# A tuned two-batch block on one core: the first batch's FFN and q, k, v put ahead of the second's, four maxima put between the last chunks' steps, squares and scaled inputs given to ScalarE

## The chip, the cores and the metric

The kernel runs on one core of a Trainium2 chip. The metric is device time in microseconds (us) of the whole program. Each time is one execution; the median of several is compared. The engines are PE (TensorE, matmuls and transposes), DVE (VectorE), ACT (ScalarE), POOL (GpSimd) and SP (SyncE, which issues most of the DMAs). Each engine runs its own instructions strictly in the order in which they are written and waits for the others through semaphores.

## The reference

`x` has 2 batches of 1024 tokens of width 128. Four blocks are added to it one after the other; each takes a layer norm (LN) of what came before:

```
x = x + mixer(LN(x))    # rmsnorm, in/gate projection, two depthwise convolutions, projections
x = x + ffn(LN(x))      # relu(h)^2, then a 512 -> 128 projection; ternary weights plus a low-rank part
x = x + attention(LN(x))# 16 heads of width 8, softmax over the 1024 tokens of the batch
x = x + ffn(LN(x))      # the same FFN again
```

The change concerns the first FFN and the LN, q, k and v of the attention, and the start of the attention itself.

## The kernel before

The 2048 tokens are four chunks of 512 (0 and 1 are the first batch, 2 and 3 the second). Everything is in fp32, and matmuls of fp32 show twice in the trace. The stages of the part in question, for a chunk `c`:

- `stats`, `norm` (DVE, lines 738 to 761; the root in between is ACT's, L520) make the LN: mean and variance of x, then two tiny instructions for scale and shift, then four `tensor_scalar` of 128x128 that write the scaled input `h`.
- `turn_h` (PE, L1060) transposes `h` into PSUM, `turn_copy` (ACT, L525) copies it out as `hT`.
- `fc` (PE, L1073): four matmuls of the FFN's first layer; `rectify` (ACT, L647): four Relu out of PSUM; `squares` (DVE, L916): four squares; `proj` (PE, L1083): the second layer, 16 products. `take_tokens` (DVE, L869) adds it to x.
- After another LN, `qk` (PE, L1073) makes q and k of a chunk, `v` (L1083) makes v. `first_parts` (ACT, L638) rounds q and k to a first part, `qkv_out` (DVE, L929) makes the rest, and adds the bias to v (L933). SP stores the parts to DRAM and loads them back in the attention's layout (`store_parts`, `load_q`, `load_k`).

The attention then needs, for every query, the maximum of its scores. That work comes in 256 units: PE makes a 128x1024 block of scores (L1298), DVE reduces it (L977, `unit_max`). The first 24 units run alone; from then on each of 128 steps has two units, four blocks of exponentials (PE L1316, ACT L707) and the products with v (PE L1349). Units 0 to 23 and the first steps use the first batch only.

The order of all this is written out by hand, engine by engine. In the kernel before, PE starts each FFN chunk before it has finished the one before it, DVE makes the squares of the next chunk before it takes the result of this one, and q, k, v of chunks 0 and 1 come between `fc(3)` and `proj(2)`. Units start after the v of chunk 3.

Of the kernel before, what the change touches and what calls it, by code (L numbers as in the profile page):

```python
# [16 lines left out]
F32R = mybir.dt.float32r  # L17
ALU = mybir.AluOpType
# [3 lines left out]
P = 128  # L22
# [85 lines left out]
E_LATE = E_EXP[NI - 2, (NU - HT * (NI - 1) - LEAD) // 2 + 1, LATE_HEADS[0]]  # L108
PROJECT_AT = (2, 3)
# [21 lines left out]
WIDE_QK = WIDE_F1 + KH * NCH  # L131
WIDE_F2 = WIDE_QK + 2 * NCH

# [8 lines left out]
def m_banks(slot):  # L142
    return MBANKS[slot % 2]


def build(nc, ins, out):
# [3 lines left out]
    with ctx:  # L150
# [142 lines left out]
        part0_ready = sem("part0_ready")  # L293
        scr_done = [sem(f"scr_done{i}") for i in range(2)]
# [22 lines left out]
        def _(sp):  # L317
# [24 lines left out]
            def store_parts(c):  # L342

                b, half = divmod(c, 2)
                for w, scr in ((0, q_scr[:, b, half, :, :, :]), (1, k_scr[:, b, :, :, half, :])):
                    sp.wait_ge(wide_read, WIDE_QK + 2 * c + w + 1)
# [162 lines left out]
        def _(act):  # L509
# [12 lines left out]
            def turn_copy(i):  # L522
                c = i % NCH
                act.wait_ge(turn_mm, i + 1)
                act.activation(hT[:, c * CH:(c + 1) * CH], bank(i % 2), ACT.Copy).then_inc(turned, 1)  # L525
# [105 lines left out]
            def first_parts(c):  # L631

                for w in range(2):
                    i = WIDE_QK + 2 * c + w
                    act.wait_ge(wide_mm, i + 1)
                    if c >= 2:
                        act.wait_ge(scr_done[c % 2], STORED * (c // 2))
                    act.activation(qk_s[c % 2][:, w, 0, :].bitcast(F32R), bank(2 + i % 4), ACT.Identity,  # L638
# [10 lines left out]

            stds(1, 0)  # L650
# [5 lines left out]
            turn_copy(TURN_F1 + 2)  # L656
            stds(1, 3)
            rectify(1, WIDE_F1, 0)
            turn_copy(TURN_F1 + 3)
# [66 lines left out]
        def _(dve):  # L726
# [26 lines left out]
            def norm(f, c):  # L753
# [5 lines left out]
                                                 in1=small[:, f, 2, lo:hi], op0=ALU.mult, op1=ALU.mult))  # L759
                for i in range(lo, hi):  # L760
# [682 lines left out]
```

## Time and profile before

| | us |
|---|---|
| median of 3 runs (lowest, highest) | 534.73 (534.60, 534.86) |
| the profiled execution, its own time | 534.02 |
| its span, first to last instruction | 532.0 |

| engine | busy us | share of the span |
|---|---|---|
| PE | 499.4 | 94% |
| DVE | 443.0 | 83% |
| ACT | 352.0 | 66% |
| POOL | 69.7 | 13% |

The shares are means over stages with different limits. From 170 to 460 us both PE and DVE are nearly full with the steps; the part that is changed lies between about 89 and 163 us. A busy PE is not PE at its peak, since the ends of matmuls are modelled.

### The profile page before, as it was taken

The numbers are of one execution on the slowest core, as the hardware profiler recorded it, in microseconds if no ns is written. First come the engines' busy times: TensorE is split into PE (matmuls) and PEld (weight loads), VectorE is DVE, ScalarE is ACT, GpSimd is POOL, SyncE is SP. The second block draws the span as 40 slices with busy tenths as digits, with TensorE's granted clock in tenths as the row PEclk, the third lists the DMA queues.
The fourth block names the chain that finished last, engine by engine and source line by source line (L and its number), as shares of the span: only waits on it lengthen the run. The fifth ranks groups of instructions, "written<-read, shape, count | busy, mean of one in ns | idle before, by whom it ended". The sixth has DMA issues, their size and how long they took to land.

```text
span 532.0 us, 10257 instructions
## 1 busy us (share of the span) xinstructions
PE 499.4 (94%) x4110; PEld 228.9 (43%) x4110; DVE 443.0 (83%) x666; ACT 352.0 (66%) x679; POOL 69.7 (13%) x89
## 2 busy tenths in 40 slices
PE   3999998997899999999999999999999999998797
PEld 2454565774333333333333333333333333333476
DVE  5699249877997999999999999999999999912853
ACT  2736213343005888988888888888888888898431
POOL 4399930000010001001001000000000000000000
PEclk9999999999556999999999999999999999999999
DMA  8100000045300112002001101100200000000001
GB/s 213 36 2 2 1 9 1 1 174 196 106 1 1 42 42 75 9 1 61 24 1 47 38 2 35 48 2 22 62 2 2 2 2 3 1 1 2 0 21 60
DMA packets 14109, 17.96 MB, mean 34 GB/s; under 512 B 3599, under 2 KB 10174, under 8 KB 13550
## 3 DMA queue, kind: packets, MB, share of 16 engines
q1 hardware_dynamic: 13036, 16.58, 10.5%
q0 software_dynamic: 240, 0.46, 0.4%
q8 instruction: 32, 0.52, 0.4%
q10 hardware_dynamic: 786, 0.27, 0.2%
q14 instruction: 15, 0.12, 0.1%
HBM read 11.70 MB, written 5.24 MB: 32 GB/s over the span
## 4 chain that ended last, share of the span: by engine, by line
PE 82%; DVE 10%; ACT 4%; issue 1%; DMA 1%; SPq 0%; ACTq 0%
PE ps L1298 30%; PE ps L1349 26%; PE ps L1073 7%; PE ps L1083 6%; DVE mx L977 4%; PE ps L1316 2%; PE ps L1094 2%; DVE h L761 2%; PE ps L1119 1%; ACT gate L707 1%; PE ps L1105 1%; PE ps L1130 1%; DVE x L869 1%; PE ps L1060 1%; DVE st L738 1%
## 5 line engine op out<-in xcount | busy, mean ns | idle before, releaser
L977 DVE TENSOR_REDUCE mx<-ps 128x1 f32<-128x1024 f32 x256 | 311.7, 1224 | 14.8 <-PE ps L1298 11.6
L1298 PE MATMUL ps<-kt,qt 62*128 62x512 f32 x512 | 197.2, 469 | 6.3 <-DVE mx L977 4.7
L1316 PE MATMUL ps<-qt,kt 64*128 64x512 f32 x512 | 182.5, 450 | 1.4 <-ACT gate L707 1.3
L707 ACT ACTIVATE acc<-ps 128x512 f32<-128x512 f32 x256 | 138.3, 603 | 24.7 <-PE ps L1316 19.7
L707 ACT ACTIVATE gate<-ps 128x512 f32<-128x512 f32 x256 | 138.0, 603 | 15.2 <-PE ps L1316 9.9
L1298 PEld LDWEIGHTS ps<-kt,qt 62*128 62x128 f32 x512 | 81.4, 196 | 111.4 <-DVE mx L977 81.9
L1349 PE MATMUL ps<-gate,val 128*32 128x256 f32 (+1 forms) x976 | 81.2, 405 | 3.8 <-ACT gate L707 3.8
L1316 PEld LDWEIGHTS ps<-qt,kt 64*128 64x128 f32 x512 | 75.7, 186 | 12.7 <-ACT gate L707 5.4
L1349 PE MATMUL ps<-acc,val 128*32 128x256 f32 (+1 forms) x968 | 80.3, 403 | 0.9 <-ACT acc L707 0.9
L493 POOL TENSOR_TENSOR nm_s<-nm,nm_s 16x128 f32<-16x128 f32 x16 | 7.1, 447 | 266.8 <-ACTq L685 266.8
L1349 PEld LDWEIGHTS ps<-gate,val 128*32 128x32 f32 x976 | 19.3, 108 | 46.8 <-issue 24.8
L1349 PEld LDWEIGHTS ps<-acc,val 128*32 128x32 f32 x968 | 19.0, 108 | 45.0 <-ACT acc L707 23.7
L1083 PEld LDWEIGHTS ps<-wp_T,acc 128*128 128x128 f32 x256 | 29.4, 192 | 2.4 <-issue 2.1
L1073 PE MATMUL ps<-hT,fc_T 128*128 128x512 f32 x64 | 28.9, 595 | 0.8 <-issue 0.7
L1083 PE MATMUL ps<-wp_T,acc 128*128 128x128 f32 x256 | 29.6, 275 | 0.0
L869 DVE TENSOR_TENSOR x<-ps,x 128x512 f32<-128x512 f32 x12 | 8.3, 690 | 24.4 <-PE ps L1083 24.4
L453 POOL TENSOR_SCALAR xr<-x,xr_c,small 128x128 f32<-128x128 f32 x16 | 26.7, 1681 | 10.1 <-DVE small L821 10.1
L647 ACT ACTIVATE gate<-ps 128x512 f32<-128x512 f32 x32 | 18.0, 597 | 10.4 <-PE ps L1073 6.1
L916 DVE TENSOR_TENSOR acc<-gate 128x512 f32<-128x512 f32 x32 | 20.5, 684 | 3.0 <-ACT gate L647 3.0
L845 DVE SCALAR_TENSOR_TENSOR acc<-val,ksym,acc 128x512 f32<-128x512 f32 x32 | 21.6, 748 | 0.0
L525 ACT ACTIVATE hT<-ps 128x512 f32<-128x512 f32 x16 | 9.4, 598 | 16.9 <-PE ps L1060 16.9
L682 ACT ACTIVATE nm<-ps 16x128 f32<-16x128 f32 x16 | 4.3, 268 | 24.4 <-PE ps L1324 24.4
(179 smaller groups left out, 362.2 us busy)
## 6 DMA issues: line engine op xcount, KB each, us to landing
qt<-q_scr SPq DMA_DIRECT2D x64, 64.0 KB
kt<-k_scr SPq DMA_DIRECT2D x32, 128.0 KB
x<-in_L_attn_a_x SPq DMA_DIRECT2D x4, 256.0 KB, 5.3
q_scr<-attn SPq DMA_DIRECT2D x4, 256.0 KB, 2.2
k_scr<-attn SPq DMA_DIRECT2D x4, 256.0 KB, 2.6
q_scr<-gate SPq DMA_DIRECT2D x4, 256.0 KB, 2.3
k_scr<-gate SPq DMA_DIRECT2D x4, 256.0 KB, 2.6
qt<-nm_s SPq DMA_DIRECT2D x64, 4.0 KB
```

What stands on the lines that cost most here:

```text
L453: pool.tensor_scalar(xr[:, i, :], x[:, i, :], xr_c[:, i:i + 1], small[:, 0, 6, i:i + 1], ALU.mult, ALU.add).then_inc(xr_step, 1)
L647: act.activation(relu[:, n % NR, :], bank(2 + i % 4), ACT.Relu).then_inc(wide_read, 1)
L707: act.activation(pexp[step % NPB][:, j, :], bank(e_bank(slot)), ACT.Exp, scale=SCALE).then_inc(e_read, 1)
L845: ins = dve.scalar_tensor_tensor(out=dst, in0=src, scalar=ksym[:, k, j:j + 1], in1=dst, op0=ALU.mult, op1=ALU.add)
L869: dve.tensor_tensor(x[:, tiles, :].rearrange("p i d -> p (i d)"), bank(6 + tok[c] % 2), base[:, tiles, :].rearrange("p i d -> p (i d)"), A ...
L916: dve.tensor_tensor(r2_buf[:, c % 2, m, :], r, r, ALU.mult).then_inc(sq_ready, 1)
L977: dve.tensor_reduce(mx[:, item % 2, at:at + 1], pair(lo), AX.X, ALU.max).then_inc(m_read, 1)
L1073: mm = pe.matmul(bank(2 + i % 4), w, a, start=(k == 0), stop=(k == len(pairs) - 1))
L1083: mm = pe.matmul(bank(6 + i % 2)[:, t * P:(t + 1) * P], a, w, start=(k == 0), stop=(k == len(group) - 1))
L1298: mm = pe.matmul(bank(m_banks(M_UNIT[u])[keys]), qt[r][rows, half, jj, c * P:(c + 1) * P], kt[r][rows, jj, keys, :], start=True, stop=True)
L1316: pe.matmul(bank(e_bank(slot)), kt[r][rows, jj, s // TC, s % TC * P:(s % TC + 1) * P], qt[r][rows, half, jj, :], start=True, stop=True).th ...
L1349: mm = pe.matmul(bank(O_BANK)[VW * j:VW * (j + 1), cols], v4[n % NV][:, s, j, lo:lo + VW], pexp[step % NPB][:, j, cols], start=first and l ...
```

## The change

Five things are changed, all between the FFN's first chunk and unit 24.

- PE's order: `fc(0)`, `fc(1)`, then the projections of chunks 0 and 1 in one piece, then `fc(2)`, then q, k, v of chunks 0 and 1, then `fc(3)` and both other projections. Units 0 to 3 stand between the LN, q, k, v of chunks 2 and 3.
- ACT makes the squares of chunks 2 and 3 (`rectify_square`, Relu and Square in turn) and the scaled inputs `h` of the attention's LN for chunks 2 and 3 (`normed`).
- DVE loses those; its order becomes: both takes and LNs of the first batch, both `qkv_out`, then the second batch's with the maxima 0 to 3 between them.
- q and k of a chunk have banks of their own (`QK_BANKS`) and semaphores of their own. `fc(3)` waits until DVE has read q and k of chunks 0 and 1, since it uses the same banks.
- Some token products go to bank 1 (`tok_bank`), and the last transposes to bank 0 (`turn_bank`), so that units can have banks 4 to 7.

```diff
+AMONG = 4
+ON_ACT = ((2, 2), (2, 3))
+QK_BANKS = ((2, 3), (4, 5), (2, 3), (2, 3))
+def turn_bank(i):
+    return 0 if i == TURN_QKV + NCH - 1 else i % 2
+def tok_bank(i):
+    return 1 if i in (TOK_F1[3], TOK_V[2], TOK_V[3]) else 6 + i % 2
...
+            def rectify_square(c):
+                for m in range(KH + 1):
+                    if m < KH:
+                        n = KH * c + m
+                        act.wait_ge(wide_mm, WIDE_F1 + n + 1)
+                        act.wait_ge(sq_ready, n - NR + 1)
+                        act.activation(relu[:, n % NR, :], bank(2 + (WIDE_F1 + n) % 4), ACT.Relu).then_inc(wide_read, 1)
+                    if m:
+                        n = KH * c + m - 1
+                        act.wait_ge(wide_read, WIDE_F1 + n + 1)
...
+                        act.activation(r2_buf[:, c % 2, m - 1, :], relu[:, n % NR, :], ACT.Square).then_inc(sq_ready, 1)
+            def normed(f, c, k):
+                act.wait_ge(coef_ready, k)
+                for i in range(TC * c, TC * (c + 1)):
+                    ins = act.activation(h[:, i, :], x[:, i, :], ACT.Identity, scale=small[:, f, 2, i:i + 1],
+                                         bias=small[:, f, 3, i:i + 1])
+                ins.then_inc(xn_ready, 1)
...
             stds(2, 0)
-            rectify(2, WIDE_F1, 0)
+            stds(2, 1)
+            rectify_square(2)
             turn_copy(TURN_QKV)
-            stds(2, 1)
-            rectify(3, WIDE_F1, 0)
             turn_copy(TURN_QKV + 1)
             first_parts(0)
             first_parts(1)
+            rectify_square(3)
             stds(2, 2)
+            normed(2, 2, 1)
             turn_copy(TURN_QKV + 2)
             stds(2, 3)
+            normed(2, 3, 2)
             first_parts(2)
...
+            squares(0, WIDE_F1, TOK_F1)
+            norm(1, 3)
+            squares(1, WIDE_F1, TOK_F1)
+            take_normed(0)
+            take_normed(1)
+            qkv_out(0)
+            qkv_out(1)
+            take_normed(2)
+            unit_max(0)
+            take_normed(3)
+            unit_max(1)
+            qkv_out(2)
+            unit_max(2)
+            unit_max(3)
+            qkv_out(3)
+            for u in range(AMONG, NU):
...
             def qk(c):
                 pe.wait_ge(turned, TURN_QKV + c + 1)
+                pe.wait_ge(wide_read, WIDE_F1 + KH * (3 if c < 2 else 4))
+                if c == 3:
+                    pe.wait_ge(qk_read, 2 * c)
...
+            proj(0, 0, TOK_F1)
+            proj(1, 0, TOK_F1)
+            fc(2, TURN_F1, WIDE_F1)
+            turn_h(2, TURN_QKV)
+            turn_h(2, TURN_QKV + 1)
+            qk(0)
+            qk(1)
+            v(0)
+            v(1)
+            pe.wait_ge(qk_read, 4)
+            fc(3, TURN_F1, WIDE_F1)
+            proj(2, 0, TOK_F1)
+            proj(3, 0, TOK_F1)
+            turn_h(2, TURN_QKV + 2)
+            pe.wait_ge(tok_read, TOK_F1[2] + 1)
+            unit(0)
+            unit(1)
+            qk(2)
+            v(2)
+            unit(2)
+            turn_h(2, TURN_QKV + 3)
+            unit(3)
+            qk(3)
+            v(3)
```

PE's order before, from the second FFN chunk on (`fc_T` is the first layer, `wp_T` the second, `ident,h` a transpose of `h`, `att_T` q, k and v, `kt,qt` the units):

```order
L1073 MATMUL ps<-hT,fc_T 128x512 x4
L1083 MATMUL ps<-wp_T,acc 128x128 x16
L1060 MATMUL ps<-ident,h 128x128 x4
L1073 MATMUL ps<-hT,fc_T 128x512 x4
L1083 MATMUL ps<-wp_T,acc 128x128 x16
L1060 MATMUL ps<-ident,h 128x128 x4
L1073 MATMUL ps<-hT,fc_T 128x512 x4
L1060 MATMUL ps<-ident,h 128x128 x4
L1073 MATMUL ps<-hT,att_T 128x512 x2
L1083 MATMUL ps<-att_T,hT 128x128 x4
```

PE's order after the change, from the same place:

```order
L1117 MATMUL ps<-hT,fc_T 128x512 x4
L1104 MATMUL ps<-ident,h 128x128 x8
L1127 MATMUL ps<-wp_T,acc 128x128 x32
L1117 MATMUL ps<-hT,fc_T 128x512 x4
L1104 MATMUL ps<-ident,h 128x128 x8
L1298 MATMUL ps<-hT,att_T 128x512 x4
L1127 MATMUL ps<-att_T,hT 128x128 x8
L1117 MATMUL ps<-hT,fc_T 128x512 x4
L1127 MATMUL ps<-wp_T,acc 128x128 x32
```

Two transposes stand ahead of the first projection now, the first layer of chunk 3 has moved behind q, k, v of the first batch, and between the transposes of the attention's `h` and q there is no other PE work any more.

ACT's order before, from the Relu of chunk 2 to the first parts of q and k (`gate<-ps` is a Relu, `hT` a copy of the transposes, `small` a root):

```order
L647 ACTIVATE gate<-ps 128x512 x4
L525 ACTIVATE hT<-ps 128x512
L520 ACTIVATE small<-small 128x4
L647 ACTIVATE gate<-ps 128x512 x4
L525 ACTIVATE hT<-ps 128x512
L638 ACTIVATE attn<-ps,ob_T 128x512 x2
```

ACT's order after the change (`acc<-gate` is a Square, the second row of two roots belongs to the LNs of chunks 0 and 1):

```order
L531 ACTIVATE small<-small 128x4 x2
L667 ACTIVATE gate<-ps 128x512 x2
L674 ACTIVATE acc<-gate 128x512
L667 ACTIVATE gate<-ps 128x512
L674 ACTIVATE acc<-gate 128x512
L667 ACTIVATE gate<-ps 128x512
L674 ACTIVATE acc<-gate 128x512 x2
L536 ACTIVATE hT<-ps 128x512 x2
L648 ACTIVATE attn<-ps,ob_T 128x512 x2
```

Both roots now stand ahead of chunk 2's Relu, and four Relu and four Square stand ahead of the copy that q of chunk 0 needs; before, the copy of chunk 0 stood behind chunk 2's Relu alone.

DVE's order after the change, where the maxima have come in (`mx<-ps` is a maximum of a unit):

```order
L1000 TENSOR_REDUCE mx<-ps 128x1
L908 TENSOR_TENSOR x<-ps,x 128x512
L774 BN_STATS st<-x 128x6 x4
L779 BN_AGGR mv<-st 128x2 x4
L783 TENSOR_SCALAR small<-mv 128x4
L793 RECIPROCAL small<-small 128x4
L794 SCALAR_TENSOR_TENSOR small<-mv,small 128x4
L1000 TENSOR_REDUCE mx<-ps 128x1
L967 SCALAR_TENSOR_TENSOR attn<-ps,ob_T,attn 128x512 x2
L971 TENSOR_TENSOR us<-ps,bv_bc 128x512
L1000 TENSOR_REDUCE mx<-ps 128x1 x2
```

Before, no maximum stood ahead of the last `us<-ps,bv_bc`, and four `h<-x,small` followed each LN.

## Rows read from the trace of the kernel before

**Rows 1.** Stages: start:end, length, busy PE, PEld, DVE, ACT, POOL, granted clock, DMA, GB/s.

```profile
97.00:132.00 35.00, 31.53 (x184) 22.68 (x182) 27.17 (x84) 13.21 (x25) 0.00 (x0) 1.00 0.36 129
...
170.00:460.00 290.00, 284.83 (x2744) 107.56 (x2742) 279.98 (x247) 252.20 (x485) 12.33 (x23) 1.00 0.09 24
```

**Rows 2.** DVE in order of time: start, length, instruction, [idle before, releaser].

```profile
93.46 1.11 DVE L761 TENSOR_SCALAR h<-x,small 128x128 f32<-128x128 f32 x4
94.49 2.49 DVE L916 TENSOR_TENSOR acc<-gate 128x512 f32<-128x512 f32 x4
...
104.82 0.69 DVE L869 TENSOR_TENSOR x<-ps,x 128x512 f32<-128x512 f32 x1 [1.02 <-PE ps L1083]
...
106.87 0.17 DVE L747 TENSOR_SCALAR small<-mv 128x4 f32<-128x4 f32 x1
...
107.72 1.11 DVE L761 TENSOR_SCALAR h<-x,small 128x128 f32<-128x128 f32 x4
...
113.78 1.61 DVE L929 SCALAR_TENSOR_TENSOR gate<-ps,ob_T,gate 128x512 fp32r<-128x512 f32 x2 [0.41 <-ACT gate L638]
115.30 0.68 DVE L933 TENSOR_TENSOR us<-ps,bv_bc 128x512 f32<-128x512 f32 x1
...
132.87 7.39 DVE L977 TENSOR_REDUCE mx<-ps 128x1 f32<-128x1024 f32 x6 [1.00 <-PE ps L1298]
```

**Rows 3.** PE in order of time, from the first projection to the first units.

```profile
93.61 3.73 PE L1083 MATMUL ps<-wp_T,acc 128*128 128x128 f32 x32
...
105.06 3.60 PE L1073 MATMUL ps<-hT,fc_T 128*128 128x512 f32 x8
108.89 0.66 PE L1060 MATMUL ps<-ident,h 128*128 128x128 f32 x4 [0.23 <-DVE h L761]
109.38 1.88 PE L1073 MATMUL ps<-hT,att_T 128*128 128x512 f32 x4
111.10 1.05 PE L1083 MATMUL ps<-att_T,hT 128*128 128x128 f32 x8
...
114.60 7.31 PE L1083 MATMUL ps<-wp_T,acc 128*128 128x128 f32 x64
...
132.13 0.74 PE L1298 MATMUL ps<-kt,qt 62*128 62x512 f32 x4 [1.47 <-DVE us L933]
```

**Rows 4.** ACT in order of time, around the first parts of chunk 0.

```profile
107.18 1.55 ACT L647 ACTIVATE gate<-ps 128x512 f32<-128x512 f32 x3
...
110.02 0.59 ACT L525 ACTIVATE hT<-ps 128x512 f32<-128x512 f32 x1
110.50 1.49 ACT L638 ACTIVATE attn<-ps,ob_T 128x512 fp32r<-128x512 f32 x2
```

**Rows 5.** ACT by line and shape: count, busy us in all, mean ns.

```profile
L552 ACT ACTIVATE val<-ps,vcol 128x512 f32<-128x512 f32 x8 | 5.5, 688 | 3.3 <-PE ps L1073 3.2
...
L682 ACT ACTIVATE nm<-ps 16x128 f32<-16x128 f32 x16 | 4.3, 268 | 24.4 <-PE ps L1324 24.4
...
L595 ACT ACTIVATE attn<-xy 128x512 f32<-128x512 f32 x1 | 0.6, 631 | 0.0
```

**Rows 6.** SP's queue: the first load of k, issue time.

```profile
119.24 2.70 SPq L361 DMA_DIRECT2D kt<-k_scr  x4
```

**Rows 7.** As in Rows 1, around where the granted clock falls, and in the tail.

```profile
134.00:136.00 2.00, 1.45 (x4) 0.76 (x4) 2.00 (x3) 0.00 (x0) 0.00 (x0) 0.84 0.46 131
...
145.00:163.00 18.00, 16.71 (x32) 7.09 (x31) 16.88 (x15) 0.42 (x2) 1.66 (x2) 0.50 0.00 1
...
168.00:170.00 2.00, 2.00 (x14) 0.69 (x14) 1.21 (x2) 1.09 (x2) 0.00 (x0) 0.63 0.03 8
...
492.00:494.00 2.00, 0.63 (x4) 0.42 (x4) 0.96 (x3) 1.83 (x4) 0.00 (x0) 1.00 0.00 0
```

**Rows 8.** DVE in order of time, at the first steps of the attention.

```profile
163.43 1.23 DVE L977 TENSOR_REDUCE mx<-ps 128x1 f32<-128x1024 f32 x1 [0.30 <-PE ps L1298]
...
170.51 6.21 DVE L977 TENSOR_REDUCE mx<-ps 128x1 f32<-128x1024 f32 x5 [0.29 <-PE ps L1298]
```

More of the change, by code:

```diff
@@ L130 @@
 CONV_BANKS = (0, 1, 6, 7)
[L131 to L132 removed]
+WIDE_F2 = WIDE_F1 + KH * NCH
+QK_BANKS = ((2, 3), (4, 5), (2, 3), (2, 3))
 def e_bank(slot):
@@ L524, in turn_copy @@
                 act.wait_ge(turn_mm, i + 1)
-                act.activation(hT[:, c * CH:(c + 1) * CH], bank(i % 2), ACT.Copy).then_inc(turned, 1)
+                act.activation(hT[:, c * CH:(c + 1) * CH], bank(turn_bank(i)), ACT.Copy).then_inc(turned, 1)
             def ev(k, dst, src, func=ACT.Copy, **kw):
@@ L759, in norm @@
                                                  in1=small[:, f, 2, lo:hi], op0=ALU.mult, op1=ALU.mult))
+                if (f, c) in ON_ACT:
+                    dve.sem_inc(coef_ready, 1)
+                    return
                 for i in range(lo, hi):
@@ L951, in _ @@
             mix_stats(3)
-            squares(0, WIDE_F1, TOK_F1)
-            norm(1, 3)
-            for c in range(NCH):
-                if c + 1 < NCH:
-                    squares(c + 1, WIDE_F1, TOK_F1)
-                if c == 2:
-                    qkv_out(0)
-                    qkv_out(1)
-                take_tokens(TOK_F1, c)
-                dve.wait_ge(tok_read, TOK_F1[c] + 1)
-                chunk_stats(2, c)
-                norm(2, c)
-            qkv_out(2)
-            qkv_out(3)
             def unit_max(u):
@@ L1003, in projected, with take_normed @@
                 chunk_stats(3, c)
-            for u in range(NU):
+            def take_normed(c):
+                take_tokens(TOK_F1, c)
+                dve.wait_ge(tok_read, TOK_F1[c] + 1)
+                chunk_stats(2, c)
+                norm(2, c)
+            squares(0, WIDE_F1, TOK_F1)
[14 more added lines that the diff above has]
+            for u in range(AMONG, NU):
                 n, at = divmod(u, 2 * HT)
@@ L1078, in tokens @@
                 if i >= 2:
-                    pe.wait_ge(tok_read, i - 1)
+                    pe.wait_ge(tok_read, i if tok_bank(i) == tok_bank(i - 1) else i - 1)
                 for t in range(TC):
@@ L1301, in max_mm, with unit, loads @@
                     mm.then_inc(m_mm, 1)
+            def unit(u):
+                max_unit(u)
+                max_mm(u, 0)
+                max_mm(u, 1)
+            def loads(n):
+                return (n // NBUF + 1) * LOADS + 32
+            fc(0, TURN_F1, WIDE_F1)
+            turn_h(1, TURN_F1 + 1)
+            fc(1, TURN_F1, WIDE_F1)
+            turn_h(1, TURN_F1 + 2)
+            turn_h(1, TURN_F1 + 3)
+            proj(0, 0, TOK_F1)
[22 more added lines that the diff above has]
+            v(3)
             def e_free(slot):
@@ L1353, in pv @@
                     mm.then_inc(pv_mm, 1)
-            def loads(n):
-                return (n // NBUF + 1) * LOADS + 32
             def project(c):
@@ L1362, in project @@
                 tokens(TOK_AO[c], lambda t: [(h[:, TC * c + t, :], att_T[:, 3, :])])
-            pe.wait_ge(turned, TURN_QKV + NCH)
-            pe.wait_ge(wide_read, WIDE_QK + 2 * NCH)
-            pe.wait_ge(tok_read, TOK_V[-1] + 1)
-            for u in range(HT + LEAD):
+            for u in range(AMONG, HT + LEAD):
                 if u == HT + TURN_MAX_AT:
+                    pe.wait_ge(qk_read, 2 * NCH)
+                    pe.wait_ge(tok_read, TOK_V[-1] + 1)
                     turn_max(0)
-                max_unit(u)
-                max_mm(u, 0)
-                max_mm(u, 1)
+                unit(u)
             for hn in range(NI):
```

52 lines of the change are left out of this document (16 added, 36 removed).

## The prediction

> **What bounds the kernel now.** I read the views in this order: the stages, the chain that ended last, the instructions of DVE, PE and ACT in order of time around the change, then the granted clock. By the stages, PE is busy 31.5 and DVE 27.2 of the 35 us from 97 to 132, ACT only 13.2; from 170 on PE has 284.8 and DVE 280.0 of 290 us [rows 1]. So what the first FFN, q, k, v and the 24 leading units lose or gain is not made up later: the steps have no slack, and the end moves with the start of the units. I therefore take one meeting point, the moment when DVE can start unit 4 with all of chunk 3's q, k and v behind it. In the kernel before, DVE starts unit 0 at 132.87 and takes six maxima in 7.39 us, 1.23 each, so unit 4 starts at 137.8 [rows 2]. In the new order units 0 to 3 are done by then too, so the comparison is like for like.
>
> The chain through this stretch changes hands: a projection on PE, then DVE's add, statistics, root and scaling (from 104.82 to 107.72 + 1.11 = 108.83, 4.01 us in all, 2.22 of it up to the variance, 2.86 up to the scaling), then transposes, ACT's copy, q on PE, ACT's first part [rows 2 to 4]. The old order lays these chains beside the next chunk's FFN. I ask what the new order lays beside them.
>
> **The new order, step by step, on the clock of the old trace.** The prices below are from rows at full clock; what the clock does is the term after.
>
> 1. Up to DVE's second set of squares (94.49 + 2.49 = 97.0) nothing moves. But `proj(0)`, at 93.61 before, now stands behind the transposes of chunk 3, and their `h` is ready at 93.46 + 1.11 = 94.6 [rows 2, 3]. With 0.66 for them it starts at 95.2. Two projections in one piece take 7.31 [rows 3]: results at 99.0 and 102.5, PE free at 102.4.
> 2. DVE has chunk 0's `h` at 99.0 + 4.0 = 103.0, then chunk 1's variance at 105.2. ACT's root of chunk 1 (0.2) stands ahead of chunk 2's Relu, so these, whose input `fc(2)` gave from 103.4 on, start at 105.5.
> 3. ACT now has four Relu and four Square. Relu back to back take 1.55 for three, 0.52 each [rows 4]. A Square is not in the trace. The nearest row is a copy of the same shape out of SBUF, 0.63 alone [rows 5]; back to back that is about 0.53. Eight make 4.2: 109.7. Only then come the copies of the attention's transposes, which PE had ready at 106.3 and 107.6; the first is done at 110.3. PE has nothing else written ahead of q, so it stands from 107.6 to 110.3, DVE from 107.1 on.
> 4. q of chunk 0 from 110.3: ACT's first part starts 1.12 later (109.38 to 110.50) and takes 0.7 [rows 3, 4], DVE from 112.2. PE does q and k of both chunks, 4 x 0.86, and `v(0)`, 1.05: 114.85. DVE needs `v(0)` before chunk 1's parts: 0.68 and two parts in 1.61 give 117.1 [rows 2].
> 5. `fc(3)` waits for exactly that. 3.44 of it and 3.73 of `proj(2)` give 124.3 (chunk 2's squares were done long before). ACT's squares of chunk 3 end at 122.3 by the price of step 3, in time for `proj(3)`.
> 6. DVE takes chunk 2 at 124.3; scale and shift are ready at 127.2. ACT makes four scaled inputs. Nearest rows: 16x128 takes 0.27; a bias column lifts 0.60 to 0.69 at 512 columns, so 0.09 for each of two columns; 0.45 less the 0.08 that back to back saves is 0.37 [rows 4, 5]. Four make 1.5 against DVE's 1.11: 128.8. PE transposes, then makes unit 0 (0.74) [rows 3]: DVE starts the maximum at 130.1.
> 7. DVE's order puts that maximum ahead of the take of chunk 3, whose product is ready at 128. So chunk 3: 131.3 + 2.9 = 134.2, ACT's inputs by 135.8. Behind them stand the first parts of chunk 2, 2 x 0.69: 137.2. DVE meanwhile does the second maximum and waits; parts and v of chunk 2 until 138.7, maxima 2 and 3 until 141.2, parts and v of chunk 3 (2.3), whose products are there by then: 143.5.
>
> Unit 4 starts at 143.5 instead of 137.8: +5.7 us. SP has the same stores and loads in the same order. Its load of k ends 6.6 us after the last part of chunk 1 (119.24 + 2.70 against 113.78 + 1.61) [rows 2, 6]: now at 123.7, and unit 0 comes at 129.4, so even several us for the landing are covered. If that cover went, unit 0 would wait by as much. DVE does lose two sets of squares, 2 x 2.49, and two of `h`, 2 x 1.11, 7.2 in all [rows 2]; that work was taken from an engine that now stands still for longer than it saves.
>
> The unknown prices bound this term. With a Square at 0.50 and an input at 0.25 each (no cost for the columns) the same steps give +4.6; with 0.70 and 0.37, +6.4. I take 5.7.
>
> On the price of ScalarE the Trainium skill, "ScalarE: Activation LUTs", section "What ACT_TABLE_LOAD costs", gives 186 ns plus 0.833 ns a column, 93 ns more for each pointer operand, and 93 ns less back to back. By it an input is about 0.39 and a Square 0.52, both estimates, and the sum would be +5.9. The table loads of ACT stay as they were in the order.
>
> **The granted clock.** Before, it falls from 2.4 to 1.2 GHz inside 134 to 136 (mean 0.84), is 0.50 over 145 to 163 and comes back inside 168 to 170 [rows 7]. It fell after PE had gone thin: from 130.66 to 134.0 it had 0.74 us of work, then 1.45 in 2 us [rows 3, 7]. In the tail 0.63 of 2 us did not cost it [rows 7]. In the new order PE does only 0.88 us, all transposes, from 105.8 to 110.3, thinner and longer than where it fell. So I expect the clock at 1.2 GHz for the start of q, k, v. The 4.5 us of PE work in step 4 are dense, and it should come back within them or in `fc(3)`. Bounds: 0 if it doesn't fall, 4.5 if all of step 4 runs at half. Before, it took from 162 to 169 to come back, which is near the upper end, but on thinner work than these full 128-row products; I take half, 2.3. The later fall, in the leading units, I expect as before: those units leave PE as thin as they did. If it did not fall there, the four maxima from 163.43 to 170.51 would take 4 x 1.24 instead of 7.1: up to 2.1 us less [rows 8].
>
> Sum: 534.0 (the profiled execution's own time) + 5.7 + 2.3 = 542.0. That execution lay 0.7 under the median shown, so I keep the room above.
>
> **Rivals.**
>
> The clock holds at 110: the steps alone, 534.0 + 5.7 = 539.7, and 537.6 if it also holds into the attention. For it: the tail's thin 2 us. Against: the stretch here is twice as long. Chance 0.27.
>
> The clock stays at half until unit 0: `fc(3)` and `proj(2)` double as well, 7.2 more on top of 4.5: 551. For it: 34 us at half before. Against: that was thin work throughout. Chance 0.06.
>
> DVE is the bound and ACT has room: then taking 7.2 us off DVE is worth up to that, 534.0 - 7.2 = 526.8. For it: ACT is at 13.2 of 35 us and DVE at 27.2 [rows 1], and the projections that DVE waits for could come in time. It decides only if the copy for q of chunk 0 comes by about 105 instead of 110.3, that is, if ACT's two roots and eight instructions do not stand in its way; by ACT's order they do. The rule for it is in the Trainium skill, "Perfetto Trace Analysis", section "Optimizing Scalar/DVE Operations": with DVE saturated, handing work to Scalar may pay. Chance 0.08.
>
> The change doesn't do what it says, no difference: the waits moved, but a later stage takes them up. Rows 1 leave 5 us of PE idle in 290, spread over 128 steps. Chance 0.04.
>
> **How the numbers follow.** 0.55 for the forecast, 0.27, 0.06, 0.08 and 0.04 for the others. What a measurement of this kernel can tell from no change is about 0.2%, 1.1 us. Slower: 0.55 + 0.27 + 0.06 = 0.88; same 0.04; faster 0.08. The range goes from 534.0 + 4.6 - 2.1 = 536.5 to 534.0 + 6.4 + 4.5 + 0.7 = 545.6, rounded to 546; it holds the forecast and the first rival.
>
> **What would show it.** In the profile of the changed kernel: PE idle of 2 to 3 us before the first q, released by ACT's copy; DVE idle of about 5 us before chunk 0's second parts and of 6 before the take of chunk 2; a Square of 0.5 to 0.65 us; the first maximum with 2 to 3 us of idle before it and the take of chunk 3 behind it; unit 4's maximum 5 to 8 us later than before; a granted clock of 0.5 somewhere in 108 to 118. I am wrong if the first q starts before 107, if the maxima 0 to 3 stand in time that DVE had free anyway, or if the clock is at full through the leading units, which would show as maxima from the first steps on at 1.24 us without gaps.

## The result and the profile after

The changed kernel takes 540.91 us (median of 4, 540.25 to 544.62) against 534.80 for the kernel before on the same chip (534.60 to 535.28): ratio 1.013, 95% interval [1.009, 1.017]. It is slower by 6.1 us. The profiled execution is the one of 540.25 us, its span 538.4 us; 0.31 us of what it has more lies ahead of the stretch in question (the first squares start at 90.96 instead of 90.65).

The stages of the kernel after, as in [rows 1] (start:end, length, busy PE, PEld, DVE, ACT, POOL, clock, DMA, GB/s):

```profile
97.00:132.00 35.00, 29.78 (x176) 21.36 (x174) 15.72 (x53) 15.01 (x31) 0.00 (x0) 1.00 0.26 91
...
176.00:466.00 290.00, 284.83 (x2742) 107.78 (x2742) 279.66 (x247) 251.91 (x484) 12.37 (x23) 1.00 0.09 24
```

The steps, 6 us later, have the same 284.8 and 279.7 us of work in 290: what the stretch ahead of them lost is passed on. In the 35 us to 132 DVE has 15.7 us of work instead of 27.2, ACT 15.0 instead of 13.2, and PE less than before too, 29.8 instead of 31.5. DVE's freed time is not time gained; PE, whose work has to be done, got less of it done by 132.

PE of the kernel after, as in [rows 3] (start, length, instruction, [idle before, releaser]):

```profile
95.44 7.31 PE L1127 MATMUL ps<-wp_T,acc 128*128 128x128 f32 x64
...
106.02 0.60 PE L1104 MATMUL ps<-ident,h 128*128 128x128 f32 x4
...
110.15 3.70 PE L1298 MATMUL ps<-hT,att_T 128*128 128x512 f32 x8 [2.29 <-ACT hT L536]
...
116.84 3.70 PE L1117 MATMUL ps<-hT,fc_T 128*128 128x512 f32 x8 [1.21 <-DVE gate L967]
...
138.14 3.78 PE L1298 MATMUL ps<-hT,att_T 128*128 128x512 f32 x4
```

The first projection stands 1.8 us later than at 93.61, behind the transposes (1.5 without the 0.31); PE waits 2.29 us for ACT's copy ahead of the first q, and 1.21 us ahead of `fc(3)`. Before, the next chunk's FFN stood ahead of the transposes for q, and PE waited 0.23 us there [rows 3].

ACT of the kernel after, as in [rows 4, 5]:

```profile
105.38 0.21 ACT L531 ACTIVATE small<-small 128x4 f32<-128x4 f32 x1 [3.71 <-DVE small L783]
...
106.45 0.63 ACT L674 ACTIVATE acc<-gate 128x512 f32<-128x512 f32 x1
...
108.44 1.17 ACT L674 ACTIVATE acc<-gate 128x512 f32<-128x512 f32 x2
109.48 1.10 ACT L536 ACTIVATE hT<-ps 128x512 f32<-128x512 f32 x2
...
127.10 1.65 ACT L680 ACTIVATE h<-x,small 128x128 f32<-128x128 f32 x4 [0.50 <-DVEq L797]
```

From the root at 105.38 to the copies at 109.48 ACT never stands still: eight Relu and Square in turn. The transposes for the first copy were on PE at 106.02 and took 0.60, so that copy stands in ACT's queue for nearly 3 us with its input ready.

DVE of the kernel after, as in [rows 2]:

```profile
112.03 1.61 DVE L967 SCALAR_TENSOR_TENSOR attn<-ps,ob_T,attn 128x512 fp32r<-128x512 f32 x2 [4.88 <-ACT attn L648]
114.78 0.69 DVE L971 TENSOR_TENSOR us<-ps,bv_bc 128x512 f32<-128x512 f32 x1 [1.13 <-PE ps L1127]
...
124.15 0.69 DVE L908 TENSOR_TENSOR x<-ps,x 128x512 f32<-128x512 f32 x1 [6.77 <-PE ps L1127]
...
130.16 1.22 DVE L1000 TENSOR_REDUCE mx<-ps 128x1 f32<-128x1024 f32 x1 [3.15 <-PE ps L1321]
131.30 0.68 DVE L908 TENSOR_TENSOR x<-ps,x 128x512 f32<-128x512 f32 x1
...
140.97 0.75 DVE L967 SCALAR_TENSOR_TENSOR gate<-ps,ob_T,gate 128x512 fp32r<-128x512 f32 x1 [0.20 <-ACT gate L648]
142.68 0.75 DVE L967 SCALAR_TENSOR_TENSOR gate<-ps,ob_T,gate 128x512 fp32r<-128x512 f32 x1 [0.95 <-ACT gate L648]
...
143.94 2.35 DVE L1000 TENSOR_REDUCE mx<-ps 128x1 f32<-128x1024 f32 x2
```

The four long waits alone are 4.88 + 1.13 + 6.77 + 3.15 = 15.9 us. Unit 4 starts at 143.94, which is 52.98 after the first squares. In the kernel before (two rows of DVE there, the take of chunk 2 and unit 4) it starts at 137.67, and 137.67 - 90.65 = 47.02:

```profile
118.38 0.69 DVE L869 TENSOR_TENSOR x<-ps,x 128x512 f32<-128x512 f32 x1 [2.39 <-PE ps L1083]
...
137.67 1.23 DVE L977 TENSOR_REDUCE mx<-ps 128x1 f32<-128x1024 f32 x1
```

So +5.96. The rest of the program adds 0.1 to 0.2, of which more than all is at the first steps: their four maxima take 169.47 to 176.98, 7.5 us, against 7.1 [rows 8]. With the 0.31 ahead this makes the 6.4 us of span.

```profile
169.47 1.23 DVE L1000 TENSOR_REDUCE mx<-ps 128x1 f32<-128x1024 f32 x1 [0.30 <-PE ps L1321]
...
176.98 6.23 DVE L1000 TENSOR_REDUCE mx<-ps 128x1 f32<-128x1024 f32 x5 [0.74 <-PE ps L1321]
```

The granted clock after, as in [rows 7]:

```profile
104.00:132.00 28.00, 22.78 (x122) 15.07 (x120) 11.12 (x35) 14.65 (x29) 0.00 (x0) 1.00 0.32 113
...
134.00:136.00 2.00, 0.06 (x1) 0.06 (x1) 1.38 (x2) 1.76 (x5) 0.00 (x0) 0.90 0.00 0
136.00:142.00 6.00, 6.00 (x12) 2.95 (x13) 5.02 (x6) 2.37 (x5) 0.00 (x0) 0.50 0.47 175
142.00:144.00 2.00, 1.78 (x12) 1.23 (x11) 1.32 (x3) 0.64 (x1) 0.00 (x0) 0.89 0.68 262
...
146.00:176.00 30.00, 27.09 (x69) 11.46 (x69) 26.13 (x23) 5.85 (x11) 1.67 (x2) 0.50 0.13 34
```

It is at 2.4 GHz through the whole of q, k, v of the first batch, falls to 1.2 GHz inside 134 to 136, where PE had 0.06 us of work in 2 us, comes back for a moment at 142 to 146 and is at half through the units, as before. It falls at about the same time as before [rows 7], but here q and k of chunk 3 (138.14) are still to come. They take 3.78 us instead of 1.98, and DVE waits 0.20 and 0.95 us for their first parts.

### The profile page after: what moved, and what is told of

The parts are those of the page before. It is cut to its first block, busy times and chain, and to the rows that moved or that the text cites. A ratio compares the mean times of both kernels' runs of the same rounds, so it can differ in the third digit from the quotient of the medians.

```text
span 538.4 us, 10259 instructions
## 1 busy us (share of the span) xinstructions
PE 502.0 (93%) x4110; PEld 231.1 (43%) x4110; DVE 435.6 (81%) x650; ACT 359.5 (67%) x695; POOL 69.5 (13%) x89
## 4 chain that ended last, share of the span: by engine, by line
PE 78%; DVE 12%; ACT 6%; issue 2%; DMA 1%; SPq 0%; ACTq 0%; DVEq 0%
PE ps L1321 30%; PE ps L1412 25%; PE ps L1127 5%; PE ps L1117 5%; DVE mx L1000 4%; PE ps L1379 2%; PE ps L1138 2%; DVE h L800 2%; ACT gate L743 2%; DVE st L774 2%; PE ps L1298 1%; DVE x L908 1%; PE ps L1163 1%; PE ps L1149 1%; PE ps L1174 1%
## 5 line engine op out<-in xcount | busy, mean ns | idle before, releaser
L743 ACT ACTIVATE gate<-ps 128x512 f32<-128x512 f32 x256 | 138.0, 604 | 15.2 <-PE ps L1379 9.9
L531 ACT ACTIVATE small<-small 128x4 f32<-128x4 f32 x12 | 2.4, 204 | 26.5 <-DVE small L783 26.5
L657 ACT ACTIVATE gate<-ps 128x512 f32<-128x512 f32 x24 | 13.9, 597 | 9.1 <-PE ps L1117 6.1
L499 POOL COPY val<-us 128x256 f32<-128x256 f32 x8 | 3.1, 400 | 126.7 <-DVE us L971 73.2
L1117 PEld LDWEIGHTS ps<-hT,fc_T 128*128 128x128 f32 x64 | 11.5, 190 | 15.3 <-issue 11.9
```

Of the source, the lines that this page charges most:

```text
L657: act.activation(relu[:, n % NR, :], bank(2 + i % 4), ACT.Relu).then_inc(wide_read, 1)
L743: act.activation(pexp[step % NPB][:, j, :], bank(e_bank(slot)), ACT.Exp, scale=SCALE).then_inc(e_read, 1)
L1117: mm = pe.matmul(bank(2 + i % 4), w, a, start=(k == 0), stop=(k == len(pairs) - 1))
```

## The experiments

My theory: the loss is the written order (PE has nothing beside the first batch's chain), plus ACT's queue (squares ahead of the copy for q, scaled inputs dearer than DVE's), plus in some executions the clock. The rivals: ACT's queue is nearly all of it; the maxima in between are; or DVE's freed time is worth something after all. S is the start of the first squares; "unit 4" is its start minus S, the same meeting point in each profile (47.02 before, 52.98 after). Medians are compared with the kernel before on the same chip. The intervals of the runs that keep the changed order overlap with those of the changed kernel, so what a part of the change costs is read from one profile of each run, and not from its median; a second profile of the changed kernel has unit 4 at 53.03.

**Chunk 2's squares on DVE again, the rest as changed.**

```diff
-            rectify_square(2)
+            rectify(2, WIDE_F1, 0)
...
             take_normed(1)
+            squares(2, WIDE_F1, TOK_F1)
             qkv_out(0)
```

> The changed kernel, but DVE makes the squares of chunk 2 again, between its second LN and the parts of chunk 0, where it stands still for 4.9 us; ACT has four Relu alone ahead of the copies. Theory (the written order costs, and ACT's squares are one part of it): the copy that the first q waits for ends about 1.5 us earlier, the first q starts at about 108.7 instead of 110.2, unit 4 at about 142.5 instead of 143.9, the time is about 1.4 us under the changed kernel's 540.9: 539.5. Rival A (ScalarE's share is the whole cost, the order is harmless): 3 us or more come back, 538 or less. Rival C (the clock alone makes the difference): no change, 540.9.

540.06 us (4) against 535.73, ratio 1.0097 [1.0058, 1.0135]. Unit 4 at 51.30: 1.7 less than in the changed kernel. S is at 91.94. DVE of this run, then one row of ACT and one of PE:

```profile
108.05 2.49 DVE L955 TENSOR_TENSOR acc<-gate 128x512 f32<-128x512 f32 x4
111.84 1.61 DVE L967 SCALAR_TENSOR_TENSOR attn<-ps,ob_T,attn 128x512 fp32r<-128x512 f32 x2 [1.31 <-ACT attn L648]
...
123.96 0.69 DVE L908 TENSOR_TENSOR x<-ps,x 128x512 f32<-128x512 f32 x1 [6.77 <-PE ps L1128]
```

```profile
108.82 0.60 ACT L657 ACTIVATE gate<-ps 128x512 f32<-128x512 f32 x1 [0.80 <-DVE acc L955]
```

```profile
137.86 3.35 PE L1299 MATMUL ps<-hT,att_T 128*128 128x512 f32 x4 [0.79 <-DVE attn L967]
```

The squares go into DVE's wait of 4.88 us and leave 1.31 of it. They are not quite free there, since ACT's fourth Relu waits 0.80 us for them. Up to the take of chunk 2, 32.02 after S instead of 33.19, the run gains 1.17 us; these are the squares. The other 0.51 comes behind the take of chunk 3, where less of q and k runs at half clock (3.35 us instead of 3.78). So ACT's queue is a part of the loss and not most of it.

**The written order alone: all squares and scaled inputs on DVE, units 0 to 3 behind the v of chunk 3.**

```diff
-AMONG = 4
-ON_ACT = ((2, 2), (2, 3))
+AMONG = 0
+ON_ACT = ()
...
-            rectify_square(2)
+            rectify(2, WIDE_F1, 0)
...
-            rectify_square(3)
+            rectify(3, WIDE_F1, 0)
...
+            squares(2, WIDE_F1, TOK_F1)
             qkv_out(0)
             qkv_out(1)
+            squares(3, WIDE_F1, TOK_F1)
             take_normed(2)
...
```

> The changed order of PE and DVE alone: squares and scaled inputs of all chunks on DVE, and units 0 to 3 behind the v of chunk 3 as before the change. Theory: most of the loss stays, since PE has nothing beside the chain of one batch: the first projection still stands behind two transposes, the first q still waits for LN, transposes and copy, and the other FFN chunks still wait for q and k; unit 4 at about 142.0 against 137.8 before the change, about 4.2 us over the kernel before: 539.0. Rival A (ScalarE's share): the kernel before's 534.8. Rival B (the maxima in between): 534.8 as well.

539.77 us (3, 538.35 to 540.24) against 535.73, ratio 1.0075 [1.0049, 1.0101]; a fourth execution of 745.5 us, at a mean granted clock of 0.561, is left out. Unit 4 at 51.93, +4.91 over before. This profile has what the other lacks: the clock falls at the first q. PE, then the two stretches (columns as above), then DVE (S at 91.74):

```profile
109.76 5.40 PE L1294 MATMUL ps<-hT,att_T 128*128 128x512 f32 x8 [1.12 <-ACT hT L536]
```

```profile
110.00:112.00 2.00, 2.00 (x3) 0.73 (x3) 0.33 (x1) 0.65 (x2) 0.00 (x0) 0.53 0.00 0
112.00:114.00 2.00, 2.00 (x4) 0.86 (x3) 0.77 (x2) 0.92 (x2) 0.00 (x0) 0.62 0.05 19
```

```profile
125.46 0.69 DVE L906 TENSOR_TENSOR x<-ps,x 128x512 f32<-128x512 f32 x1 [2.25 <-PE ps L1123]
...
143.67 1.22 DVE L998 TENSOR_REDUCE mx<-ps 128x1 f32<-128x1024 f32 x1
```

The four q and k take 5.40 us instead of 3.70: 1.70 of the 4.91 is the clock, and the order itself is 3.21. DVE's take of chunk 2 confirms it: 33.72 after S here, 32.02 in the run above, where the clock held; chunk 3's squares, on ACT there and on DVE here, make no difference. The order costs more than 3.21 up to that take, 32.02 - 27.73 = 4.29 over before, and wins 1.08 back behind it: before, DVE waited 1.00 us ahead of unit 0 [rows 2], and here unit 0 follows v of chunk 3 without a wait. From the take to unit 4 this run needs 18.21, the run above, with ACT's inputs and the maxima in between, 19.28, and the changed kernel 19.79. So the 5.96 comes apart as 3.21 for the order, 1.17 for chunk 2's squares, and 1.58 for the inputs, the maxima and the clock's fall inside 134 to 136. Of these, 0.51 goes with how much of q and k of chunk 3 runs at half.

**No maxima in between, the rest as changed.**

```diff
-AMONG = 4
+AMONG = 0
...
             take_normed(2)
-            unit_max(0)
             take_normed(3)
-            unit_max(1)
             qkv_out(2)
-            unit_max(2)
-            unit_max(3)
             qkv_out(3)
...
```

> The changed kernel with units 0 to 3 behind the v of chunk 3 again, all else as changed. Theory: the maxima in between lie mostly in time in which DVE waits for ACT's scaled inputs or first parts; taking them out brings chunk 3 forward by some 3 us but puts four maxima, 4.9 us, behind it again, so the time stays within 0.5 us of 540.9 (by the steps, 0.3 more). Rival B (the first maximum, which DVE's order puts ahead of the take of chunk 3 with 3.2 us of idle, is the cost): 2 us or more less, 538.9 or under.

543.42 us (540.19, 541.58, 545.26, 545.52) against 535.73, ratio 1.0144 [1.0095, 1.0192]. I expected the time within 0.5 us of 540.9; the median is 2.5 us over it. Two of the four executions lie near 545 at a mean clock of 0.956; the other two, at 0.965, do not, and the profile is of one of these. Unit 4 there is at 52.04, 0.9 less, but the span from S is 447.35 against 447.44: what the profile gains at unit 4 it loses behind it. From the take of chunk 2 to unit 4 it needs 18.85, at full clock all the way, against 18.21 in the run of the order alone and 19.79 in the changed kernel. So of the 1.58 at unit 4 about 0.6 are ACT's inputs, and 0.9 the maxima in between with the clock's fall. By the end of the profile the maxima are neither the loss nor a gain; the median of four executions in two groups does not decide it.

**The old order, squares of chunks 2 and 3 on ACT.**

```diff
...
-            rectify(2, WIDE_F1, 0)
+            rectify_square(2, WIDE_F1, TOK_F1)
...
-            rectify(3, WIDE_F1, 0)
+            rectify_square(3, WIDE_F1, TOK_F1)
...
-                if c + 1 < NCH:
+                if c == 0:
                     squares(c + 1, WIDE_F1, TOK_F1)
```

> The kernel before, with ScalarE making the squares of chunks 2 and 3 (Relu and Square in turn, as in the change) and DVE none of them; the order else as before. Theory: in the old order the FFN of the next chunk lies beside the chain, ACT's eight instructions for a chunk end before PE needs them, and DVE's freed 5 us turn into waiting for projections: no difference within 0.3 us of 534.8. Rival A: 1.4 us or more over it, as the squares cost in the changed order. A third possibility, that DVE bounds this stretch: up to 5 us less.

534.93 us (10) against 535.73, ratio 0.9985 [0.9973, 0.9997]; the span from S is 441.59 against 441.35. DVE gives up 5 us of squares and gets next to nothing: 0.8 us by the medians, none in the profile. Its take of chunk 1 and its second parts of chunk 0:

```profile
105.98 0.69 DVE L885 TENSOR_TENSOR x<-ps,x 128x512 f32<-128x512 f32 x1 [3.42 <-PE ps L1099]
...
113.55 1.41 DVE L945 SCALAR_TENSOR_TENSOR attn<-ps,ob_T,attn 128x512 fp32r<-128x512 f32 x2 [3.55 <-ACT attn L638]
```

Before, it waited 1.02 us ahead of that take [rows 2], and ahead of these second parts not at all, since it made the squares of chunk 3 there (DVE of the kernel before):

```profile
111.22 1.55 DVE L929 SCALAR_TENSOR_TENSOR attn<-ps,ob_T,attn 128x512 fp32r<-128x512 f32 x2
```

The waits took up the freed time. ACT's queue delays these second parts here too: they come 113.55 - 91.81 = 21.74 after S instead of 111.22 - 90.65 = 20.57. But PE starts q 18.7, the next projections 24.0, and DVE the take of chunk 2 27.7 us after S in both kernels. The copy for that q still waits 1.41 us for its transposes, so the squares ahead of it cost nothing, and the delay of the second parts reaches nothing that PE waits for.

**PE's wait ahead of the first q filled with five matmuls that nothing reads.**

```diff
             turn_h(2, TURN_QKV + 1)
+            pe.wait_ge(tok_read, TOK_F1[1] + 1)
+            for i in range(5):
+                pe.matmul(bank(7)[:, 0:2 * P], wp_T[:, 0, :], fc_T[:, 0:2 * P], start=True, stop=True)
             qk(0)
```

> The changed kernel with five matmuls that nobody reads (full weights, 256 columns each, about 0.43 us each at full clock) put on TensorE between the transposes of the attention's h and the first q, where it stands still for 2.3 us; they leave no part of the result out. Theory of the clock (the executions near 544 to 545 us are those in which the clock falls at the first q and makes q, k and v of the first batch run at 1.2 GHz): all executions lie together, 540 to 541.5, none above 543, and in the profile the granted clock is 1.00 from 104 to 130. Rival (the spread has another origin, or TensorE's idle time there has nothing to do with the clock): executions at 544 to 545 come up as often as in the changed kernel; if the extra matmuls come late, the chain and the time grow by up to 0.5 us.

541.31 us (6: 540.11 to 542.60, all at a mean clock of 0.962) against 535.09, ratio 1.0108 [1.0088, 1.0129]. In its profile the five matmuls take 2.32 us, PE no longer waits ahead of the first q, and the clock is 1.00 from 104 to 130, as it is without them. The changed kernel itself, run again beside it:

> The changed kernel once more, on the same chip as the filled one. Theory of the clock: two groups of executions, 540 to 541.5 and 543.5 to 545.5, the second a quarter to a half of all, with a mean granted clock lower by some 0.005. Rival: one group within 1 us.

541.21 us (6), ratio 1.0115 [1.0089, 1.0141]; one execution of 544.73 at 0.956, the others 540.49 to 541.36 at 0.962 to 0.964. Its profile, too, has the clock at 1.00 from 104 to 134. With the first set, 2 of the 10 executions are near 544.7, fewer than the quarter to a half that I expected. None of the six filled ones is; with two in ten that can be chance. The filling gives no time to the usual execution.

**The first projection ahead of the two transposes again, the rest as changed.**

```diff
             fc(1, TURN_F1, WIDE_F1)
+            proj(0, 0, TOK_F1)
             turn_h(1, TURN_F1 + 2)
             turn_h(1, TURN_F1 + 3)
-            proj(0, 0, TOK_F1)
             proj(1, 0, TOK_F1)
```

> The changed kernel with the first projection back ahead of the two transposes of chunks 2 and 3. Theory (step 1 of the working: what stands ahead of the first projection on TensorE delays the whole chain of the first batch): the projection starts 1.8 us earlier, at about 93.6; the second one must then let the transposes pass, so the second LN, the copy for the first q and unit 4 come 1.4 us earlier: unit 4 about 51.6 us behind the first set of squares instead of 53.0, the time 539.5. Rival (the chain is held by ScalarE's queue alone, not by where it begins): the copy for the first q stays where it is, and so does the time, 540.9.

540.17 us (4, one of them 543.94) against 535.34, ratio 1.0102 [1.0071, 1.0133]. PE, with S at 90.78:

```profile
93.74 3.73 PE L1127 MATMUL ps<-wp_T,acc 128*128 128x128 f32 x32
...
108.97 3.70 PE L1298 MATMUL ps<-hT,att_T 128*128 128x512 f32 x8 [2.28 <-ACT hT L536]
```

The first q comes 18.19 after S instead of 19.19, unit 4 at 52.14, 0.8 less. I expected 1.4. The projection itself starts 1.5 earlier after S (2.96 instead of 4.48), but now both transposes stand between it and the second one, for which DVE waits; 1.0 is left there. The 0.8 is a part of the order's 3.21.

**The old order, its leading units filled.** One unread 256-column matmul a unit and three ahead, to keep the clock up where it fell before [rows 7].

```diff
+            def fill(n, at):
+                for i in range(n):
+                    pe.matmul(bank(at)[:, 0:2 * P], wp_T[:, 0, :], fc_T[:, 0:2 * P], start=True, stop=True)
...
+            fill(3, 0)
...
                 max_mm(u, 1)
+                fill(1, O_BANK)
...
```

> The kernel before, with one matmul that nobody reads (256 columns, full weights) behind each of the 24 leading units and three ahead of them; nothing is left out. Theory: the clock falls there because the leading units leave TensorE thin; with the filling it stays at 2.4 GHz, the units come at DVE's own pace, 1.13 to 1.16 us instead of 1.27, and the first steps run at full clock (4.9 instead of 7.1 us for four maxima): about 2.5 + 2.1 = 4.6 us less than the kernel before, near 530.5. Rival: the clock falls all the same; then the extra matmuls make each unit on TensorE longer than DVE's maximum and the time grows by 10 us or more.

535.60 us (12) against 535.09, ratio 1.0012 [0.9995, 1.0028]: the expected gain is missing. DVE, then the clock (columns as above):

```profile
133.33 23.13 DVE L977 TENSOR_REDUCE mx<-ps 128x1 f32<-128x1024 f32 x18 [0.84 <-PE ps L1298]
```

```profile
136.00:164.00 28.00, 28.00 (x91) 12.93 (x90) 26.55 (x22) 0.42 (x2) 1.66 (x2) 1.00 0.11 30
...
166.00:168.00 2.00, 1.86 (x10) 1.02 (x14) 1.25 (x2) 2.00 (x6) 0.00 (x0) 0.67 0.00 0
168.00:172.00 4.00, 4.00 (x24) 1.25 (x20) 2.43 (x2) 1.78 (x5) 0.00 (x0) 0.50 0.00 0
```

The clock does stay up. But 18 maxima take 23.13 us, 1.285 each, since a unit and its filler keep PE full (28.00 of 28 us); and the fall only moves to the first steps, where it costs more: 7.9 us for their first four maxima instead of 7.1.

**The old order with unit 0 early.** The waits of the kernel before suggest it: PE stood 1.47 us ahead of unit 0, DVE 1.00 [rows 2, 3], and DVE another 1.45 ahead of the last parts of chunk 3 (DVE of the kernel before):

```profile
129.67 1.61 DVE L929 SCALAR_TENSOR_TENSOR gate<-ps,ob_T,gate 128x512 fp32r<-128x512 f32 x2 [1.45 <-ACT gate L638]
```

Unit 0 goes between the last transposes and the q of chunk 3, its maximum between the two last `qkv_out`; q, k and v of chunk 3 get other banks, so that unit 1 need not wait for DVE, and the waits that stood ahead of the units move to a later one.

```diff
...
             qkv_out(2)
+            unit_max(0)
             qkv_out(3)
...
-            for u in range(NU):
+            for u in range(1, NU):
...
+def wide_bank(i):
+    return 2 + (i - 2) % 4 if i in (WIDE_QK + 6, WIDE_QK + 7) else 2 + i % 4
+def tok_bank(i):
+    return 1 if i == TOK_V[3] else 6 + i % 2
...
             turn_h(2, TURN_QKV + 3)
+            pe.wait_ge(wide_read, WIDE_QK + 4)
+            unit(0)
             qk(3)
             v(3)
```

> The kernel before, with one thing of the change alone: unit 0 stands between the last transposes and the q of chunk 3, its maximum between the parts of chunks 2 and 3, and q and k of chunk 3 and v of chunk 3 have other banks so that unit 1 need not wait for DVE. Theory: in the old order DVE has a gap of 1.45 us before chunk 3's parts and of 1.0 us before the first unit; the maximum (1.2 us) fills the first and unit 1 is ready for the second: about 2.2 us less, 532.6 to 533. Rival B (maxima in between delay the chunk): 534.8 or more.

531.99 us (6) against 535.09, ratio 0.9939 [0.9919, 0.9959]: faster than both. DVE of this run:

```profile
130.08 1.22 DVE L984 TENSOR_REDUCE mx<-ps 128x1 f32<-128x1024 f32 x1
131.61 1.61 DVE L940 SCALAR_TENSOR_TENSOR gate<-ps,ob_T,gate 128x512 fp32r<-128x512 f32 x2 [0.31 <-ACT gate L649]
...
133.74 3.48 DVE L984 TENSOR_REDUCE mx<-ps 128x1 f32<-128x1024 f32 x3
137.40 2.36 DVE L984 TENSOR_REDUCE mx<-ps 128x1 f32<-128x1024 f32 x2 [0.18 <-PE ps L1284]
```

The maximum takes 1.14 of the 1.45 and leaves 0.31; and unit 1, at 133.74, follows v of chunk 3 without the 1.00 that DVE waited ahead of unit 0. Unit 4 (at 137.40, S at 92.58) comes 44.82 after S, 2.2 less than before, as expected. So a maximum in between pays where it meets a wait that is there, and the old order had one; the other half of the gain is the wait that the banks spare. The medians differ by 3.1, which is 0.9 more. The profiled execution, 533.77 at a mean clock of 0.964, is the longest of the six; four of them have 0.970 or 0.971, and where they gain more no profile shows.

**The same with ACT's table for the exponentials loaded early**, by one 1-column Exp where ACT waits.

```diff
...
             negate(0)
+            act.activation(exp_once[:, :], ident[:, 0:1], ACT.Exp)
```

> The old order with unit 0 early, and one Exp of a single column on ScalarE right behind the first negated maxima, so that the load of the table for Exp (1.28 us) comes while ScalarE waits, and not ahead of the first exponential; its result is read by nobody, nothing is left out. Theory: the load stands on the path at the first step, where VectorE waits 1.2 us behind it, so 1.2 us less than the kernel with unit 0 early: about 530.8. Rival: VectorE or TensorE wait there for something else (the shifts' DMA, the slow clock): no difference, 532.0.

531.60 us (6) against 535.34, ratio 0.9929 [0.9914, 0.9945], the fastest version; the span from S is 438.08, 1.1 less than without. ACT of this run:

```profile
152.99 1.28 ACT L706 ACT_TABLE_LOAD   x1
...
160.96 2.08 ACT L720 ACTIVATE gate<-ps 128x512 f32<-128x512 f32 x4 [6.47 <-PE ps L1342]
```

The load's 1.28 us lies in a wait now. By the medians this step alone (531.60 and 531.99) can't be told from none. The two profiles show it at the first steps, where 1.0 of the 1.1 arises: there DVE waited 1.19 us behind the first maximum, and now it does not.

**The last one with a filler of half the length in each leading unit.**

```diff
+            def fill(n, at):
+                for i in range(n):
+                    pe.matmul(bank(at)[:, 0:P], wp_T[:, 0, :], fc_T[:, 0:P], start=True, stop=True)
...
                 unit(u)
+                fill(1, 0 if u < HT + TURN_MAX_AT else O_BANK)
```

> The one with the early table, and a matmul of 128 columns that nobody reads behind each leading unit (half of the earlier filling, which stretched a unit from 1.27 to 1.29 us); nothing is left out. Theory: at full clock the unit on TensorE and this matmul take less than VectorE's 1.13 to 1.16 us, so the 23 leading units take some 2.5 us less; with the load gone from the first step the clock may also hold there, 1 to 2 us more: 527 to 528.5. Rival: the short matmuls do not keep the clock up, and each then costs about 0.2 us at half clock: 533 or more. Second rival: the clock holds in the units but falls at the first steps as with the longer filling: about 529.

543.45 us (5) against 535.34, ratio 1.0147 [1.0128, 1.0166]. The clock falls inside 136 to 138 all the same, and the time is 12 us over the same kernel without fillers: the first rival, by more than I had thought. DVE of this run:

```profile
139.07 1.23 DVE L986 TENSOR_REDUCE mx<-ps 128x1 f32<-128x1024 f32 x1 [0.18 <-PE ps L1286]
140.94 1.22 DVE L986 TENSOR_REDUCE mx<-ps 128x1 f32<-128x1024 f32 x1 [0.65 <-PE ps L1286]
```

A unit with its filler takes 1.87 us at half clock, where the units of the kernel before, at half clock too, follow each other at about 1.27 (four in the 5.07 us from 155.70 to 160.77): 0.6 us more, three times the 0.2 that I had put for it.

## Why the prediction was right or wrong, point by point

- **The meeting point and no slack behind it**: right. Unit 4 came 5.96 later against 5.7, and the end moved with it. The starting point was read a little wrong: before, unit 4 starts at 137.67 and not at 137.8, since maxima that follow each other overlap.
- **Steps 1 to 4**: right. The first projection at 95.44 (95.2), the first q at 110.15 (110.3), chunk 0's parts on DVE at 112.03 (112.2); the measured ones include the 0.31 ahead. The run with chunk 2's squares back on DVE confirms that they stood on the path (1.17).
- **Step 5**: right, `fc(3)` at 116.84 and the take at 124.15 (117.1, 124.3).
- **Steps 6 and 7**: right up to the take of chunk 3, and then in the number alone: the first maximum at 130.16 (130.1), the take of chunk 3 at 131.30 (131.3), unit 4 at 143.94 (143.5). That the last of these comes out so close is in part luck. I had chunk 3's products there when DVE asks for them; q and k of chunk 3 ran at half clock, a fall that I did not expect there, and DVE waited 0.20 + 0.95 us for their first parts. Against that, maxima 2 and 3 were done at 140.78 and not at 141.2.
- **The prices**: four scaled inputs took 1.65 (1.5), a Square 0.63 alone and about 0.5 back to back (0.53). By the figures of the Trainium skill, "ScalarE: Activation LUTs", section "What ACT_TABLE_LOAD costs", the estimates were 0.39 and 0.52; the trace has 1.65 / 4 = 0.41 and 1.17 - 0.63 = 0.54, and agrees.
- **The load of k**: its cover held. Its issue ends at 123.5 (123.7 by [rows 6]), and unit 0 starts at 129.39 behind the transposes, without a wait (SP's queue of the kernel after, then PE):

```profile
120.83 2.70 SPq L372 DMA_DIRECT2D kt<-k_scr  x4
```

```profile
129.39 0.74 PE L1321 MATMUL ps<-kt,qt 62*128 62x512 f32 x4
```

- **The clock term, +2.3 at the first q**: this is the step that failed. In both profiles of the changed kernel the clock holds from 104 to 134, and the 0.5 in 108 to 118 that I had named as a sign is absent. The usual execution is that of my first rival, 534.0 + 5.7 = 539.7, with 0.26 more in the steps, 0.31 ahead and 0.1 to 0.2 behind. The fall that I took for the likeliest case is there in the profile of the order alone, where it costs 1.70. In 2 of 10 executions of the changed kernel, at a mean clock of 0.956 instead of 0.962, the time is 3.5 to 4 us longer; by these means they have some 2 x 0.006 x 540 = 6.5 us more at half clock (a share of time at half lowers the mean by half of it), an estimate, and q and k of chunk 3 took 3.78 us at half and 1.98 at full, so work that takes 6.5 us at half takes some 3.4 at full. The 3.1 us lost by that fit a fall at the first q, but no profile shows where it lies. My error was to weigh the fall as a yes or no of the kernel (0.55 to 0.27). By the mean clocks, the time at half differs between executions of one kernel; if the longer ones are those with this fall, most escape it. The Trainium skill, "TensorE: Matmul & The Clock Gate", section "Part 1: The HAM clock gate", says of a kernel's start that the number of matmuls at the slow clock differs from run to run; the ten executions show mean clocks that differ, and not whether that is so at this place.
- **The sum**: that 542.0 lies only 1.1 over the median (540.91) is luck. It starts from 534.0, 0.8 under the median of the kernel before on the same chip (534.80); forecast was +8.0, measured +6.1, and the clock term, put at 2.3 and worth nothing at the first q, is more than the difference. The range held both the forecast and the first rival, so the median does not choose between them; the clock's rows do.
- **DVE as the bound** (7.2 us to gain): out. DVE's busy time did fall by 7.4 us (443.0 to 435.6), and its waits grew by more; in the old order as well, 5 us taken off DVE moved 0.8 us at most.

What stays open: why the clock fell at the first q in the profile of the order alone and not in those of the changed kernel, and whether that is where the two executions of 544.6 and 544.7 us lost theirs, since neither was profiled. The filled run does not settle it. No run separates the maxima in between from the clock's fall at q and k of chunk 3. The execution of 745.5 us is not explained.

## What to carry to other kernels

Work taken off an engine pays only if that engine was waited for just there (here 7.2 us off DVE went along with a loss of 6.1); before moving it, read what stands behind its new place in the other engine's queue. Price a new order along the one chain to the next meeting point, and ask at each step what lies beside the chain: here the old order had the next chunk's FFN there and the new one had nothing. One maximum put into a wait that the trace shows, with banks that spare the next unit a second wait, gained 2.2 us in the profile and 3.1 by the medians, where the reordering lost 6.

## What the hardware showed unexpectedly

- At full clock and with PE ahead, maxima of 1.22 to 1.24 us follow each other at 1.13 us (3.48 for three in the run with unit 0 early, 2 x 1.13 + 1.22), so each overlaps the next a little.
- Unread matmuls to hold the clock bought nothing here: one of 256 columns a unit kept 2.4 GHz at 1.285 us a unit and moved the fall to the first steps; one of 128 columns did not keep it and made the unit 1.87 us at half clock.
- One execution of the order alone ran at a mean clock of 0.561 and took 745.5 us; the three others of the same kernel lie between 538.35 and 540.24.
